# Two transformer layers on eight cores: value products set apart between score steps, and maxima rows copied by one engine

**Profiler page.** How to read it: one execution, slowest core, us unless ns; L and a number is a source line. 1 busy time by engine, 2 the same in 40 slices (tenths; PEclk the granted TensorE clock), 3 DMA queues, 4 the chain that set the end, 5 groups by cost and what they waited for, 6 DMA issues and landing times.

```text
span 149.7 us, 2987 instructions; the slowest of 8 cores (147.5 to 149.7 us)
## 1 busy us (share of the span) xinstructions
PE 136.6 (91%) x1073; PEld 116.0 (77%) x1073; DVE 95.7 (64%) x246; ACT 85.1 (57%) x182; POOL 40.7 (27%) x69
## 2 busy tenths in 40 slices
PE   5987999999999999999999599799898898988982
PEld 4755999988999999999977478587776675766741
DVE  0578988994656778765755624358786867765032
ACT  3116868556417776258879411353848567586940
POOL 3250361590678882000693100000030000000000
PEclk9999999999999999999999955557999999999999
DMA  5799980000000598676035518700030000000002
GB/s 87 204 315 294 301 327 13 0 0 2 4 0 0 156 301 222 158 184 162 14 106 134 151 44 174 175 0 0 2 83 0 0 4 0 0 0 4 0 0 70
DMA packets 6811, 13.82 MB, mean 92 GB/s; under 512 B 1172, under 2 KB 2814, under 8 KB 6670
## 3 DMA queue, kind: packets, MB, share of 16 engines
q1 hardware_dynamic: 6634, 13.62, 32.9%
q10 hardware_dynamic: 164, 0.02, 0.1%
HBM read 7.22 MB, written 1.74 MB: 60 GB/s over the span
## 4 chain that ended last, share of the span: by engine, by line
PE 66%; DVE 14%; ACT 7%; issue 5%; DMA 4%; POOL 1%; SPq 1%; ACTq 0%; DVEq 0%
PE banks L1148 65%; DMA x_tok<-x_dram 4%; ACT experts L533 4%; DVE actT L998 2%; DVE qp L1093 2%; DVE mx L1077 1%; DVE gt L927 1%; DVE zs L937 1%; POOL ln L708 1%; DVE stats L880 1%; POOL zl L735 1%; PE banks L1245 1%; DVE carry L945 1%; ACT W1s L476 0%; DVE z L951 0%
## 5 line engine op out<-in xcount | busy, mean ns | idle before, releaser
L533 ACT ACTIVATE experts<-banks 128x512 f32<-128x512 f32 x48 | 27.1, 600 | 13.7 <-PE banks L1148 13.0
L1080 DVE TENSOR_REDUCE mx<-banks 128x2 f32<-128x768 f32 x24 | 22.8, 956 | 7.9 <-PE banks L1148 7.8
L615 ACT ACTIVATE sil<-banks,pack 128x384 f32<-128x384 f32 (+1 forms) x32 | 16.8, 528 | 18.6 <-PE banks L1148 18.5
L1148 PE MATMUL banks<-xh,W1s 128*128 128x384 f32 (+1 forms) x128 | 25.6, 321 | 0.3 <-DVE actT L998 0.2
L998 DVE SCALAR_TENSOR_TENSOR actT<-banks,pack,sil 128x384 f32<-128x384 f32 (+1 forms) x32 | 17.3, 548 | 6.7 <-ACT sil L615 6.4
L1148 PE MATMUL banks<-experts,actT 128*128 128x128 f32 x160 | 20.6, 276 | 0.0
L1148 PEld LDWEIGHTS banks<-xh,W1s 128*128 128x128 f32 x128 | 19.5, 190 | 1.2 <-ACT xh L484 0.5
L1148 PEld LDWEIGHTS banks<-experts,actT 128*128 128x128 f32 x160 | 19.5, 191 | 0.2 <-issue 0.2
L1148 PE MATMUL banks<-xl,W1s 128*128 128x384 f32 (+1 forms) x64 | 14.7, 311 | 0.6 <-DVE xl L892 0.6
L1148 PE MATMUL banks<-qp,kz 128*128 128x128 f32 (+1 forms) x64 | 13.2, 339 | 1.2 <-ACT experts L533 1.2
L983 DVE SCALAR_TENSOR_TENSOR x_tok<-banks,w,x_tok 128x128 f32<-128x128 f32 x40 | 11.8, 345 | 3.7 <-PE banks L1148 2.9
(11 more groups left out here) (226 smaller groups left out, 230.0 us busy)
## 6 DMA issues: line engine op xcount, KB each, us to landing
experts<-experts_dram SPq DMA_DIRECT2D x7, 384.0 KB, 12.3
qp<-qp SPq DMA_DIRECT2D x1, 1792.0 KB, 9.1
W1s<-kz SPq DMA_DIRECT2D x2, 624.0 KB
pack<-pack_dram SPq DMA_DIRECT2D x1, 1028.0 KB, 15.1
W1s<-kz SPq DMA_DIRECT2D x2, 432.0 KB
pack<-pack_dram SPq DMA_DIRECT2D x1, 578.5 KB, 8.6
W1s<-k_held SPq DMA_DIRECT2D x4, 144.0 KB
W1s<-kz SPq DMA_DIRECT2D x2, 192.0 KB
```

What stands on the lines that cost most here:

```text
L533: S.activation(pT[:, n % 8, :], bank[score_bank(n)[0]], ACT.Exp).then_inc(p_ready, 1)
L615: S.activation(sil[:, u % 2, 0:n], bank[2 * (u % 2)][:, 0:n], ACT.Silu, bias=b1[:, j, e:e + 1]).then_inc(sil_ready, 1)
L1080: V.tensor_reduce(best, scores.rearrange("p (k r n) -> p r k n", k=3, r=2), AX.XY, ALU.max).then_inc(a_used, 1)
L1148: return pe.matmul(o, l, r_, start=first, stop=last, **k)
```

**Old kernel.**

- time, median of 3 runs: 151.99 us (151.69 to 152.01)
- the profiled execution: time, span of its slowest core: 151.84 us, 149.7 us
- spans of the 8 cores: 147.5 to 149.7 us
- PE, DVE, ACT, POOL busy: 136.6, 95.7, 85.1, 40.7 us
- mean granted clock of the cores: 0.954 to 0.943
- maxima matmuls (M) of units 0, 1, 2, 3 start: 85.49, 96.83, 104.78, 111.16 us
- VectorE's maxima copies of units 2 to 5 start: 105.11, 111.49, 117.87, 124.25 us

**Reference program.**

```python
xn = _layernorm(x)                                    # x: (4, 1024, 128)
x = x + _L0_attn_ref(xn, ...) + _L0_ffn_ref(xn, ...)  # linear attention; 8 experts, top 2
xn = _layernorm(x)
x = x + _L1_attn_ref(xn, ...) + _L1_ffn_ref(xn, ...)  # sparse attention; FFT layer
...
# _L1_attn_ref: 16 heads of 8, blocks of 64 queries; keys are every 4th key of the
# sequence (k_str) and the block's own 64 (fk_loc), with a causal mask
w = jnp.einsum('bhnqd,bhnkd->bhnqk', fq, fk) * scale + fmask
w = jax.nn.softmax(w, axis=-1)
o1 = jnp.einsum('bhnqk,bhnkd->bhnqd', w, fv).reshape(B, Hn, L, d)
```

**Patch.** Value products (P) stand one by one between score steps, where the three stood together. The maxima rows of unit 0 are copied by ScalarE and those of the others by VectorE, each in one instruction that writes both halves (source broadcast), where VectorE wrote one half and ScalarE the other. Four A steps in place of eight use strips, and the packed ones of unit 1 wait for the transfers that they read. The fillers change from 3, 2, 1 and five beside strip steps to 0, 2, 2 and two. The last value tiles, step ("V", 0, 1), move behind the first unit's maxima.

```diff
-STRIPS = 8
-BUSY, BESIDE = (3, 2, 1), (0, 0, 1, 1, 1, 1, 1, 0)
+STRIPS = 4
+BUSY, BESIDE = (0, 2, 2), (0, 0, 1, 1)
...
-LEAD_MB = (6, 7, 4, 5, 6, 7, 4, 5, 7, 6, 4)
+LEAD_MB = (6, 7, 4, 5, 6, 7, 4, 5, 7, 6, 7)
...
-RAMP_STEPS = [("K", 0, 2), ("G", 0, 2), ("G", 0, 3), ("K", 0, 3), ("A", 0, 0), ("A", 0, 1), ("V", 0, 1), ("A", 0, 2),
-              ("A", 0, 3), ("N", 0, 0), ("M", 0, 0), ("A", 1, 0), ("A", 1, 1)]
+RAMP_STEPS = [("K", 0, 2), ("G", 0, 2), ("G", 0, 3), ("K", 0, 3), ("A", 0, 0), ("A", 0, 1), ("A", 0, 2),
+              ("A", 0, 3), ("N", 0, 0), ("A", 1, 0), ("V", 0, 1), ("M", 0, 0), ("A", 1, 1)]
...
-    steps = RAMP_STEPS + [("S", 0, 0), ("A", 1, 2), ("S", 0, 1), ("A", 1, 3), ("N", 1, 0), ("S", 0, 2), ("M", 1, 0),
-                          ("S", 0, 3), ("S", 0, 4), ("A", 2, 0), ("S", 0, 5), ("A", 2, 1)]
-    for u in range(1, UNITS - 1):
+    steps = RAMP_STEPS + [("S", 0, 0), ("A", 1, 2), ("S", 0, 1), ("S", 0, 2), ("A", 1, 3), ("N", 1, 0), ("S", 0, 3),
+                          ("S", 0, 4), ("A", 2, 0), ("S", 0, 5), ("P", 0, 0), ("A", 2, 1), ("P", 0, 1), ("M", 1, 0),
+                          ("S", 1, 0), ("A", 2, 2), ("S", 1, 1), ("P", 0, 2), ("O", 0, 0), ("S", 1, 2), ("A", 2, 3),
+                          ("N", 2, 0), ("S", 1, 3), ("W", 0, 0), ("A", 3, 0), ("M", 2, 0), ("S", 1, 4), ("A", 3, 1),
+                          ("Y", 0, 1), ("S", 1, 5), ("A", 3, 2)]
+    for u in range(2, UNITS - 1):
         more = u + 2 < UNITS
-        steps += [("A", u + 1, 2)] * (u == 1)
-        steps += [("S", u, 0), ("A", u + 1, 3), ("N", u + 1, 0), ("S", u, 1)]
+        steps += [("S", u, 0), ("A", u + 1, 3), ("N", u + 1, 0), ("S", u, 1), ("P", u - 1, 0), ("S", u, 2)]
         steps += [("A", u + 2, 0)] * more
-        steps += [("P", u - 1, i) for i in range(len(PARTS))] + [("O", u - 1, 0), ("M", u + 1, 0)]
+        steps += [("S", u, 3), ("P", u - 1, 1), ("M", u + 1, 0), ("P", u - 1, 2)]
         steps += [("A", u + 2, 1)] * more
-        steps += [("S", u, 2), ("S", u, 3), ("W", u - 1, 0), ("S", u, 4)]
+        steps += [("O", u - 1, 0), ("S", u, 4), ("S", u, 5), ("W", u - 1, 0)]
         steps += [("A", u + 2, 2)] * more
-        steps += [("S", u, 5)]
-        steps += [("Y", 0, 1)] * (u == 1)
...
-                elif kind == "M":
-                    rows, own = bank[wk.misc()][0:2 * GH, 0:PW], 2 * (g // PAIRS)
+                elif kind == "M" and g == 0:
+                    both = slice(2 * (g // PAIRS), 2 * (g // PAIRS) + 2)
                     misc_full(act, wk)
                     act.wait_ge(q_table, 16)
-                    if g == 0:
-                        S.activation(qp[MAX_ROWS, own, pair(g % PAIRS)], rows, ACT.Copy).then_inc(top_ready, 1)
-                    act.wait_ge(top_ready, g + 1)
-                    S.activation(qp[MAX_ROWS, own + 1, pair(g % PAIRS)], rows, ACT.Copy).then_inc(m_used[wk.misc()], 1)
+                    S.activation(qp[MAX_ROWS, both, pair(g % PAIRS)], bank[wk.misc()][0:2 * GH, 0:PW]
+                                 .unsqueeze(1).broadcast_to([2 * GH, 2, PW]), ACT.Copy).then_inc(m_used[wk.misc()], 1)
...
-            wk.run(layer1, [step for step in STEPS if step[0] not in "KGV"])
+            wk.run(layer1, [("M", 0, 0), ("V", 0, 1)])
+            wk.run(layer1, [step for step in STEPS if step[0] not in "KGV" and step != ("M", 0, 0)])
...
-                elif kind == "M":
-                    if g:
-                        misc_full(dve, wk)
-                        V.tensor_copy(qp[MAX_ROWS, 2 * (g // PAIRS), pair(g % PAIRS)],
-                                      bank[wk.misc()][0:2 * GH, 0:PW]).then_inc(top_ready, 1)
+                elif kind == "M" and g:
+                    both = slice(2 * (g // PAIRS), 2 * (g // PAIRS) + 2)
+                    misc_full(dve, wk)
+                    V.tensor_copy(qp[MAX_ROWS, both, pair(g % PAIRS)], bank[wk.misc()][0:2 * GH, 0:PW]
+                                  .unsqueeze(1).broadcast_to([2 * GH, 2, PW])).then_inc(m_used[wk.misc()], 1)
...
-                        if n == 6:
-                            pe.wait_ge(qk_ready, 3)
...
-                    if n == 4 * PAIRS * heads:
+                    if n == 4:
+                        pe.wait_ge(q_first, GH * 16)
+                        pe.wait_ge(k_first, 2)
+                    if n == 5:
+                        pe.wait_ge(k_rows[0], 2 * 16)
+                    if n == 6:
+                        pe.wait_ge(q_rest, GH)
+                    if heads and n == 4 * PAIRS * heads:
```

More of the change, by code:

```diff
@@ L246, in build @@
         aT, G = sb("aT", [P, 2, D]), sb("G", [P, D])
-        maskr = sb("maskr", [P, NO, KW], F32R)
+        maskr = sb("maskr", [P, 2, KW], F32R)
         bvT, shift = sb("bvT", [P, P]), sb("shift", [P, D])
@@ L290, in build @@
         bplain_in, k_table, q_table = sem("bplain_in"), sem("k_table"), sem("q_table")
-        q_first, q_rest, k_first, top_ready = sem("q_first"), sem("q_rest"), sem("k_first"), sem("top_ready")
+        q_first, q_rest, k_first = sem("q_first"), sem("q_rest"), sem("k_first")
         shift_ps, shift_sb, shifted = sem("shift_ps"), sem("shift_sb"), sem("shifted")
@@ L687, in _ @@
                 S.activation(kz[0][to, r, :], k0[of, :].bitcast(F32), ACT.Copy).then_inc(k_first, 1)
-            wk.run(layer1, RAMP_STEPS[2:4] + [("V", 0, 1)])
+            wk.run(layer1, RAMP_STEPS[2:4])
             act.wait_ge(q_table, 16)
@@ L787, in masks @@
                 link(G_.memset(maskr[:, :, :].bitcast(F32), 0.0))
-                link(select(maskr[:, :, 0:NG], ALU.is_ge, MASK, -(ST - 1), 1, [[P, NO], [-ST, NG]]))
-                link(G_.tensor_tensor(maskr[:, :, NG:2 * NG], ones[:, 0:NO * NG].rearrange("p (t k) -> p t k", t=NO),
-                                      e_["otherm"].unsqueeze(2).broadcast_to([P, NO, NG]), ALU.mult))
+                link(select(maskr[:, :, 0:NG], ALU.is_ge, MASK, -(ST - 1), 1, [[P, 2], [-ST, NG]]))
+                link(G_.tensor_tensor(maskr[:, :, NG:2 * NG], ones[:, 0:2 * NG].rearrange("p (t k) -> p t k", t=2),
+                                      e_["otherm"].unsqueeze(2).broadcast_to([P, 2, NG]), ALU.mult))
                 near = maskr[:, :, 2 * NG:KW]
-                link(select(near, ALU.is_ge, MASK, 0, 1, [[0, NO], [-1, P]]))
+                link(select(near, ALU.is_ge, MASK, 0, 1, [[0, 2], [-1, P]]))
                 for lo, other in ((0, 64), (64, 0)):
@@ L1323, in layer1 @@
                     if i == 0:
-                        pe.wait_ge(top_ready, g + 1)
-                    if i == 1:
                         pe.wait_ge(*maxima[g])
[L1327 to L1333, removed]
                     b, before = score_bank(n)
```

**Predicted.** From 86 to about 102.7 us the second unit was taken as bound by its matmuls at a clock of 0.50. 151.99 less 5.5 (net removed work), 1 (clock) and 2.5 (later units) gave 143.0 us, range 139.5 to 148.0.

**Outcome.** Faster: a run takes 5.1% less time than it did.

The kernel after the change takes 144.00 us (median of 4 runs, 143.43 to 144.34) against 151.84 us for the kernel before beside it (151.13 to 152.01). The ratio is 0.9494 (95% interval 0.9442 to 0.9546), which is 7.7 us less. Ratios and their intervals leave out executions in a slower state, in which one die runs over 1% longer at a lower granted clock or the time is over 1.5% above the kernel's fastest. The profiled execution took 143.99 us; its spans are 138.3 to 142.0 us by core.

The account below looks back on a forecast made before the run.

Parts of the forecast that it names:

- The sum: Whole kernel: 151.99 less 5.5, less 1, less 2.5, about 143 us.
- the later units: Five later units: spread value products and one VectorE copy remove most of two waits, 0.5 us each, 2.5 us.
- Removed matmul work: Slow stretch, 86 to about 102.7 us: mask matmuls and fillers removed, 5.2 us.
- The mask matmuls: Slow stretch of the second attention unit: four pairs removed, 0.84 us each.
- The three fillers: Slow stretch of the second attention unit: fillers of 0.55, 0.69 and 0.63 us removed.
- The net 5 to 6 us: Second unit's slow stretch: removed work and shifts together gain 5 to 6 us, even if the clock falls as before.
- The two shifts inside the ramp: Work moved into the pause brings first maxima about 1 us earlier; value products before second maxima cost about 1 us.
- an even chance of up to 4 us more: Filled pause behind the first unit keeps the clock at 1.00: up to 4 us more, about even chance, counted 1 us.
- The single copy of the maxima rows: Later units: one VectorE copy, with spread value products, removes most waits; the doubled copy gives back about 0.3 us.
- The fall feared near 75 us: Without three fillers TensorE pauses, the clock falls, strip steps from 76.8 to 84 nearly double; 154 us, slower 0.06.

**Why the prediction was right in its time and wrong in some of its terms.**

**The result.** 143 us with a range of 139.5 to 148.0 was forecast, 144.00 us was measured. The sum forecast 9.0 us less; 7.8 us came between the medians. The parts are not those of the sum, so that the total came so near is partly luck: the ramp (everything up to the first unit's scores: strips, masks, fillers and the filled pause) was to give 6.5 us and gave 7.0 us (ratio 0.9957 with the old ramp and the new list, 0.9494 after), while the later units were to give 2.5 us and gave 0.7 us on the old ramp and nothing on the new. "The list" is the order of the steps from the first score step on, with the copies of the maxima rows.

**The main cause: TensorE's clock no longer stays at half behind the first unit's maxima.** Before the change the engine pauses 1.55 us there, the granted clock falls to 0.50 (1.2 of 2.4 GHz) on all eight cores, and it stays there for 13.6 to 17.1 us. In the profile after it, no core falls there, and seven of eight keep 1.00 from 76 to 112 us. What the low clock costs was seen on equal work: with the old ramp and the new list, one core at 0.50 for 10.2 us took 13.76 us from the first unit's maxima matmul to the second unit's maxima copy, and a core of the same execution that kept 1.00 took 9.67 us; their spans were 145.6 and 141.7 us. A run of the kernel before agrees: one core kept a mean clock of 0.988 and took 144.6 us, the other seven, at 0.943 to 0.962, took 147.0 to 149.2 us.

**The two parts of the ramp replace each other; they don't add.** One part fills the pause with the last value tiles and the first score step of the second unit; the other takes that unit's four A steps without strips and mask matmuls. With the pause opened and the four strip steps put back, nearly all is lost (150.60 us, ratio 0.9908). With the pause open alone the ratio is 0.9565 (about 145.4 us), with the strips put back alone 0.9576 (145.47 us). So on the kernel that has neither, either part saves 3.3 to 3.4% (about 5 us) and both 4.1% (6.3 us). In the profiles of all four kernels with the pause filled, no core falls at 84 to 88 us. Leaving the strips and masks out lets the fall happen, but the clock is back after 3.4 or 6.8 us in place of 10 to 20. (The intervals of the two kernels with one part each reach from 0.947 to 0.966, so the order among them, and their distance from 0.9494, is not settled; their distance from 0.9908 is.)

**Removed matmul work: forecast 5.2 us, with the clock low.** The mask matmuls were to give 3.4 us of that. With the pause open, putting strips and masks back costs 3.4% (5.2 us), more than their matmuls, since the low stretch gets longer with them. With the pause filled they cost 0.8% (1.2 us, with intervals that overlap). The three fillers were to give 1.9 us; putting the old fillers back beside the strips changed the ratio from 0.9908 to 0.9957, 0.7 us with intervals that overlap. That term was too large; why was not followed further. The net 5 to 6 us was to come "even if the clock falls as before". With the ramp changed in all but the filled pause it was 6.0 us (0.9957 to 0.9565), but the clock did not fall as before: it was low for 3.4 or 6.8 us. That number was right by luck.

**The two shifts inside the ramp came about as forecast.** The first maxima were to come about 1 us earlier: from the first strip matmul to the first unit's maxima matmul it is 5.63 us in place of 6.45 us. Value products ahead of the second unit's maxima were to cost about 1 us: two groups of 0.57 us each, start to start, stand there now.

**The clock: an even chance of up to 4 us more, counted as 1 us.** The size is that of the low clock on equal work, 4.1 us. But it was put on top of the removed work. There, with strips and masks already out, filling the pause is worth 0.7% (1.1 us, with intervals that overlap); with them in, it is worth 3.3% (5.0 us). In the profile after, the clock stood on all eight cores up to 98 us, and it is the main cause.

**The later units: forecast 2.5 us, measured about nothing.** This step failed. The chain was read rightly: the waits of 0.53 and 0.19 us for the exponentials are gone, and the period fell from 6.38 to 5.93 us, close to the 0.5 us forecast. But it was multiplied by five units and taken as a gain of the kernel. With the old list and the old copies on the new ramp, the time is 143.33 us (0.9441), not longer than 144.00 us (0.9494); with the new list on the old ramp it is 0.9957 of before. Three things stand against the shorter period. First, the value products cost more apart: 1.71 us a unit against 1.44 us together, about 1.6 us over the six units in which they are set apart, which no term of the sum had. Second, the new list brings the second unit's maxima later: on core 0 of the two profiles their copy starts at 91.47 us against 88.66 with the old list, and the last unit's at 126.48 against 126.83, so the shorter units win back little more than that delay (part of which is value products done earlier). TensorE waits 3.0 us less from 84 to 128 us, and a core whose clock stands gains 0.8 us (139.1 against 139.9 us on core 0; by the medians of all cores with a mean clock of 0.993 or more, 139.1 against 140.3 us, 1.2 us). Third, even that does not reach the kernel's time, since the slowest core is one on which the clock fell: after the change it has a mean clock of 0.976 in all four runs, with the old list 0.972 in one run and 0.988 in three. In the profile after, the new list has waits of 0.97, 0.75 and 0.95 us in 91 to 98.5 us on core 2, and behind them its clock fell (3.0 us). That these waits are the reason is not shown: seven cores with the same waits kept 1.00, and the old list has waits of 1.39 and 0.75 us in 87 to 91 us, at the end of which, from 90 to 91 us, the clock fell on four cores.

**The single copy of the maxima rows.** Forecast: together with the spread value products it removes the waits, and its double length gives 0.3 us back. With the copies as before, one half by each engine, the kernel took 143.72 us with the same period of 5.93 us: no gain from it. VectorE's copy went from 0.42 us for 256 elements to 0.68 us for 512. The Trainium skill, "VectorE: DVE Perf Modes", section "Why PSUM operands drop a tier", says that an fp32 operand in PSUM keeps an instruction at the plain rate, without the faster modes; the two durations agree, as 256 elements more cost 0.26 us, about 1 ns each.

**The fall feared near 75 us did not come.** Without the three fillers there, TensorE was busy 1.46 us of 74 to 76 (1.92 before, core 0), with one wait of 0.54 us in their place, and the clock stayed at 1.00 on all eight cores.

**What to carry to other kernels.**

Look first for a stretch whose granted clock is 0.50 and for the pause ahead of it: independent work moved into the pause can be worth more than that work's own time, here about 5 us for 1.1 us of matmuls and one score step, as long as the strip steps stood behind it, and about 1 us without them. Don't add the gain of a cure for the clock to the gain of removing work from the slow stretch; price each with the other in place. And before setting small matmuls apart to fill waits, measure what a group of them costs alone, and price the whole kernel by its slowest core: a shorter period in the later units is no gain if the new order starts them later and the slowest core is set by a fall of the clock.

**What the runs showed of the hardware beyond that.**

- **A pause of the same length does not always bring the clock down.** With the old ramp and the new list, core 0 fell behind a pause of 1.55 us and core 4 of the same execution, with one of 1.56 us and the same matmuls around it, did not. The Trainium skill, "TensorE: Matmul & The Clock Gate", Part 1, says that the gate's window is free-running and doesn't reset with a kernel, so the same kernel varies with where its work lands. The cores of this execution fit that; no run moved the pause alone to test it.
- **A busy engine did not get the clock back soon.** The same page of the Trainium skill says that activity releases the throttle. Before the change, TensorE was busy 9.15 us of the 10 us from 88 to 98 (core 0) at 0.50, and the clock rose only at about 100 us. With the pause open and four strip steps it rose at about 88.6 us, after 2.00 busy us of the 2 from 86 to 88. Which property of the strip and mask matmuls keeps it low was not isolated.
- **One core in eight sets the time.** In all four runs after the change the slowest core is one whose mean clock is 0.976 (141.7 to 142.3 us); cores with a mean clock of 0.993 or more take 138.0 to 139.5 us. In the profile it is core 2: from 97.58 us to its next maxima copy it takes 8.44 us, core 5 5.41 us (96.86 to 102.27), 3.0 us for one low stretch of 6.8 us. With the new list and the old copies, in the one run in which no core was below 0.988, the slowest core took 140.3 us and the kernel 142.43 us.
